# Norm statistics of the routing taken in the backward scan, and four places for the experts' y

**Trace summary.** One profiled execution on the slowest core, in us unless ns is written; L12 is line 12 of the kernel. 1 busy time (PEld: TensorE's weight loads), 2 busy tenths in 40 slices (PEclk: granted clock), 3 DMA queues, 4 the chain that ended last, 5 costly groups with the idle time before them and its releaser, 6 DMA issues. The chain is left out here.

```text
span 3660.8 us, 62471 instructions
## 1 busy us (share of the span) xinstructions
PE 3539.4 (97%) x15356; PEld 2082.3 (57%) x15356; DVE 3101.5 (85%) x5906; ACT 3137.6 (86%) x11858; POOL 2714.8 (74%) x2685
## 2 busy tenths in 40 slices
PE   7999999999999999999999999999897999999977
PEld 4555555555555555555555555555455777777655
DVE  5999999999999999999999999999375777777451
ACT  6999999999999999999999999999475777777651
POOL 4787877878777887878787788888464888888830
PEclk9999999999999999999999999999997999999989
DMA  1000000000000000000001000000001111211147
GB/s 47 1 1 1 13 1 1 13 1 1 1 13 1 1 13 1 1 1 13 1 1 30 1 1 1 1 1 1 1 4 37 59 56 56 59 57 56 43 164 258
DMA packets 72103, 92.66 MB, mean 25 GB/s; under 512 B 8315, under 2 KB 35970, under 8 KB 71746
## 3 DMA queue, kind: packets, MB, share of 16 engines
q1 hardware_dynamic: 66722, 85.40, 7.8%
q10 hardware_dynamic: 5024, 3.28, 0.3%
HBM read 79.75 MB, written 4.46 MB: 23 GB/s over the span
## 5 line engine op out<-in xcount | busy, mean ns | idle before, releaser
L483 POOL TENSOR_TENSOR a_s<-a_s,a_row_inv 128x1024 f32<-128x1024 f32 x512 | 973.6, 1902 | 471.4 <-DVE a_row_inv L568 471.4
L428 ACT ACTIVATE a_s<-a_ps_s,a_minus_top 128x64 f32<-128x64 f32 x4096 | 1186.6, 325 | 11.8 <-DVE a_minus_top L522 3.3
L309 PE MATMUL a_ps_s<-a_x_k,a_q_t 128*128 128x512 f32 x2048 | 967.4, 595 | 12.4 <-ACT a_s L428 11.0
L320 PE MATMUL a_ps_u<-a_a_t,x_tok 128*128 128x512 f32 x2048 | 963.7, 593 | 0.8 <-ACT a_u_t L405 0.8
L428 ACT ACTIVATION_READ_ACCUMULATOR a_s<-a_ps_s,a_minus_top 128x1 f32 x3584 | 783.0, 219 | 0.0
L555 DVE TENSOR_TENSOR a_a_t<-a_ps_t,a_c_t 128x512 f32<-128x512 f32 x1024 | 654.4, 681 | 59.0 <-PE a_ps_t L40 57.3
L489 POOL TENSOR_TENSOR a_half_sum<-a_s 128x512 f32<-128x512 f32 x512 | 653.8, 1277 | 0.4 <-POOL a_part_sum L493 0.4
L40 PEld LDWEIGHTS a_ps_t<-ident,a_s 128*128 128x128 f32 x4096 | 479.2, 141 | 272.9 <-issue 269.0
L522 DVE TENSOR_REDUCE a_minus_top<-a_ps_s 128x16 f32<-128x1024 f32 x512 | 595.0, 1162 | 10.5 <-PE a_ps_s L309 10.5
L320 PEld LDWEIGHTS a_ps_u<-a_a_t,x_tok 128*128 128x128 f32 x2048 | 359.2, 190 | 410.5 <-issue 405.3
L441 ACT ACTIVATE a_s<-a_s 128x1024 f32<-128x1024 f32 x512 | 547.0, 1068 | 2.8 <-POOL a_s L483 2.7
(11 more groups left out here) (257 smaller groups left out, 5124.2 us busy)
## 6 DMA issues: line engine op xcount, KB each, us to landing
m_reach<-sums SPq DMA_DIRECT2D x128, 256.0 KB, 3.1
r_ring_w<-in_L_ffn_weight SPq DMA_DIRECT2D x32, 1024.0 KB, 10.1
x_in<-in_x SPq DMA_DIRECT2D x8, 512.0 KB, 4.5
x_tok<-in_x SPq DMA_DIRECT2D x16, 256.0 KB, 5.8
c_c_t<-c_bc_t SPq DMA_DIRECT2D x32, 128.0 KB, 2.2
out<-r_u SPq DMA_DIRECT2D x8, 256.0 KB, 3.3
out<-r_u ACTq DMA_DIRECT2D x8, 256.0 KB, 3.8
r_y<-r_y_quad ACTq DMA_DIRECT2D x64, 2.0 KB
```

The lines of the kernel that those rows point to most:

```text
L309: last = nc.tensor.matmul(ps_s[:, t % 2, half * 512:half * 512 + 512], q_t[:, u % 2, j * P:(j + 1) * P], x_k[:, b % 2, half * 512:half * 5 ...
L320: last = nc.tensor.matmul(ps_u[:], x_tok[:, b % 2, i, :], a_t[:, u % 2, i, :], start=(i == 0), stop=(i == TILES - 1))
L428: last = nc.scalar.activation(s[:, t % RING, g * L:(g + 1) * L], ps_s[:, t % 2, g * L:(g + 1) * L], ACT.Exp, bias=minus_top[:, t % 2, g:g ...
L483: pool.tensor_tensor(view, view, row_inv[:, t % 2, :, None].to_broadcast([P, F, L]), ALU.mult).then_inc(scaled1, 1)
```

**Timings so far.**

- time, median of 3 runs (lowest to highest): 3668.79 us (3668.62 to 3671.15)
- profiled execution: its own time / its span: 3662.69 us / 3660.8 us
- busy over the span: PE, DVE, ACT, POOL: 97%, 85%, 86%, 74%
- mean granted TensorE clock: 0.984
- scans' last addition into `acc`: at 3473.1 us
- first instruction of the mixture's block: at 3475.35 us
- first `hidden` of the experts: at 3555.97 us
- last `y_bias`: at 3634.34 us

**Reference program.**

```python
# layer 1
t = t + _L1_attn_ref(_ln_t(t), ...)          # forward scan + backward scan
t = t + _L1_ffn_ref(_ln_t(t), ...)           # mixture of experts

def _ln_t(v, eps=1e-5):
    m = jnp.mean(v, axis=-1, keepdims=True)
    s = jnp.var(v, axis=-1, keepdims=True)
    return (v - m) / jnp.sqrt(s + eps)

def _L1_ffn_ref(x, gate_w, gate_b, weight1, weight2):     # E = 64 experts, K = 8, H = 512
    probs = jax.nn.softmax(x @ gate_w.T + gate_b, axis=1)  # over the tokens
    vals, idx = jax.lax.top_k(probs.transpose(0, 2, 1), K) # each expert takes 8 tokens
    pooled = ...                     # weighted sum of the expert's tokens
    h = gelu(pooled @ w1[e] + b1[e])
    out = h @ w2[e] + b2[e]
    # out, weighted again, is added to the tokens that were chosen
```

**Change tried.** In `scans`, VectorE takes `bn_stats` of a tile one step after its last addition, and `bn_aggr` a step later, into a lasting `mean_var`; two steps are added at the end of the loop. In `mixture`, `see` is gone, `root` waits for nothing but its own steps, `unit` is split two tiles to two, and every later step comes one step earlier. `y_quad` has four places in memory that `turned_c` used.

```diff
@@ scans
+            def see_row(i):
+                done = i - ITEMS // 2
+                _, b, c, _, _ = item(i)
+                dve.wait_ge(out_added, i + 1)
+                if done >= 2:
+                    dve.wait_ge(row_averaged, done - 1)
+                nc.vector.bn_stats(stats[:, i % 2], k["acc"][:, b * TILES + c, :]).then_inc(row_seen, 1)
+
+            def average_row(i):
+                done = i - ITEMS // 2
+                _, b, c, _, _ = item(i)
+                dve.wait_ge(row_seen, done + 1)
+                nc.vector.bn_aggr(k["mean_var"][:, b * TILES + c, :], stats[:, i % 2]).then_inc(row_averaged, 1)
-            for n in range(ITEMS + 3):
+            for n in range(ITEMS + 5):
...
+                if ITEMS // 2 <= n - 5 < ITEMS:
+                    average_row(n - 5)
+                if ITEMS // 2 <= n - 4 < ITEMS:
+                    see_row(n - 4)
@@ mixture
-    STEPS = GROUPS + 8
+    STEPS = GROUPS + 7
+    Y_PLACES = 4
-        y_quad, y = sb("y_quad", [P, 2, C]), sb("y", [P, SETS, 2 * C])
+        y_quad, y = turned_c[:, 0], sb("y", [P, SETS, 2 * C])
@@ TensorE
-                if 0 <= n - 2 < GROUPS:
-                    gate(n - 2)
-                s = at_step(n, 9)
+                if 0 <= n - 1 < GROUPS:
+                    gate(n - 1)
+                s = at_step(n, 8)
                 if s is not None:
                     turn_chosen(s)
-                if 0 <= n - 1 < GROUPS:
-                    turn_u(n - 1)
-                s = at_step(n, 10)
+                if n < GROUPS:
+                    turn_u(n)
+                s = at_step(n, 9)
                 if s is not None:
                     gather(s)
@@ ScalarE
             def unit(g):
                 act.wait_ge(ready, g + 1)
-                for i in range(1, GROUP):
+                for i in range(GROUP // 2, GROUP):
...
@@ GpSimd
             def root(g):
-                q = g % 2
-                pool.wait_ge(averaged, g + 1)
-                if g >= 2:
-                    pool.wait_ge(unit_first, g - 1)
-                    pool.wait_ge(unit_others, g - 1)
+                rows = slice(GROUP * g, GROUP * g + GROUP)
...
@@ VectorE
-            def see(g):
-                if g >= 2:
-                    dve.wait_ge(ready, g - 1)
-                if g >= 1:
-                    dve.wait_ge(averaged, g)
-                for i in range(GROUP):
-                    last = nc.vector.bn_stats(stats[:, g % 2, i, :], k["acc"][:, GROUP * g + i, :])
-                last.then_inc(seen, 1)
-                dve.wait_ge(seen, g + 1)
-                nc.vector.memset(pause[:], 0.0)
-                for i in range(GROUP):
-                    last = nc.vector.bn_aggr(mean_var[:, g % 2, i, :], stats[:, g % 2, i, :])
-                last.then_inc(averaged, 1)
-
             def unit(g):
                 dve.wait_ge(ready, g + 1)
-                nc.vector.tensor_scalar(u[:, GROUP * g, :], ...).then_inc(unit_first, 1)
+                for i in range(GROUP // 2):
+                    at = GROUP * g + i
+                    last = nc.vector.tensor_scalar(u[:, at, :], ...)
+                last.then_inc(unit_front, 1)
...
             def y_bias(q):
                 dve.wait_ge(y_made, q + 1)
-                if q >= 2:
-                    dve.wait_ge(y_moved[q % 2], 16 * 2 * QUAD * (q // 2))
-                nc.vector.tensor_tensor(y_quad[:, q % 2], ps_c[:, q % 2, 0:C], b2[:, q, :], ALU.add).then_inc(y_biased, 1)
+                if q >= Y_PLACES:
+                    dve.wait_ge(y_moved[q % Y_PLACES], 16 * 2 * QUAD * (q // Y_PLACES))
+                nc.vector.tensor_tensor(y_quad[:, q % Y_PLACES], ps_c[:, q % 2, 0:C], b2[:, q, :], ALU.add).then_inc(y_biased, 1)
```

More of the change, by code:

```diff
@@ L1043, in scans @@
         y0, y1, y3 = sb("y0", [P, HP]), sb("y1", [P, 2, HP]), sb("y3", [P, 2, HP])
+        stats = sb("stats", [P, 2, 6])
         square, mean, rstd = sb("square", [P, HP]), sb("mean", [P, 2]), sb("rstd", [P, 2])
@@ L1060, in scans @@
         squared, averaged, rooted = sem("squared"), sem("averaged"), sem("rooted")
+        row_seen, row_averaged = sem("row_seen"), sem("row_averaged")
         y_turned, y_copied, out_made, out_added = sem("y_turned"), sem("y_copied"), sem("out_made"), sem("out_added")
@@ L1394, in _ @@
                 i = n - 3
-                if i >= 0:
+                if 0 <= i < ITEMS:
                     side, b, c, slot, cols = item(i)
@@ L1444, in mixture @@
         u, u_t = sb("u", [P, ALL, C]), sb("u_t", [P, 2, GROUP * P])
-        stats, mean_var = sb("stats", [P, 2, GROUP, 6]), sb("mean_var", [P, 2, GROUP, 2])
-        rstd, shift = sb("rstd", [P, 2, GROUP]), sb("shift", [P, 2, GROUP])
+        rstd, shift = sb("rstd", [P, ALL]), sb("shift", [P, ALL])
         power, minus, eps = sb("power", [P, GROUP]), sb("minus", [P, GROUP]), sb("eps", [P, GROUP])
-        pause = sb("pause", [P, 1])
         gate_w, gate_t = sb("gate_w", [2 * E, C]), sb("gate_t", [C, 2 * E])
@@ L1460, in mixture @@
         gate_turned, gate_copied, b_turned, b_copied = sem("gate_turned"), sem("gate_copied"), sem("b_turned"), sem("b_copied")
-        seen, averaged, eps_added, turned_sign, rooted, ready = sem("seen"), sem("averaged"), sem("eps_added"), sem("turned_sign"), sem("rooted"), sem("ready")
-        unit_first, unit_others, u_turned, u_copied = sem("unit_first"), sem("unit_others"), sem("u_turned"), sem("u_copied")
+        eps_added, turned_sign, rooted, ready = sem("eps_added"), sem("turned_sign"), sem("rooted"), sem("ready")
+        unit_front, unit_back, u_turned, u_copied = sem("unit_front"), sem("unit_back"), sem("u_turned"), sem("u_copied")
         routed, biased, maxed, exped, inverted, scaled = sem("routed"), sem("biased"), sem("maxed"), sem("exped"), sem("inverted"), sem("scaled")
@@ L1466, in mixture @@
         h_made, h_copied, h_turned, h_biased, h_done = sem("h_made"), sem("h_copied"), sem("h_turned"), sem("h_biased"), sem("h_done")
-        y_made, y_biased, y_moved = sem("y_made"), sem("y_biased"), [sem("y_moved0"), sem("y_moved1")]
+        y_made, y_biased, y_moved = sem("y_made"), sem("y_biased"), [sem(f"y_moved{i}") for i in range(Y_PLACES)]
         returned, summed, stored = sem("returned"), sem("summed"), [sem("stored0"), sem("stored1")]
@@ L1476, in move @@
                 e = QUAD * q + r
-                queue.dma_start(y[E * par + e:E * par + e + 1, :, C * par:C * par + C], y_quad[PAD * r + par:PAD * r + B:2, q % 2, :]).then_inc(y_moved[q % 2], 16)
+                queue.dma_start(y[E * par + e:E * par + e + 1, :, C * par:C * par + C], y_quad[PAD * r + par:PAD * r + B:2, q % Y_PLACES, :]).then_inc(y_moved[q % Y_PLACES], 16)
         def rows_of(g):
@@ L1528, in turn_u @@
             def turn_u(g):
-                pe.wait_ge(unit_first, g + 1)
-                pe.wait_ge(unit_others, g + 1)
+                pe.wait_ge(unit_front, g + 1)
+                pe.wait_ge(unit_back, g + 1)
                 if g >= 2:
@@ L1611, in _ @@
                     back(n - 2)
-            for i in range(2):
-                pe.wait_ge(y_moved[i], 16 * 2 * QUAD * (QUADS // 2))
+            for i in range(Y_PLACES):
+                pe.wait_ge(y_moved[i], 16 * 2 * QUAD * (QUADS // Y_PLACES))
             spare = (ps_d, ps_a)
@@ L1633, in unit @@
                 act.wait_ge(ready, g + 1)
-                for i in range(1, GROUP):
-                    last = nc.scalar.activation(u[:, GROUP * g + i, :], k["acc"][:, GROUP * g + i, :], ACT.Identity,
-                                                bias=shift[:, g % 2, i:i + 1], scale=rstd[:, g % 2, i:i + 1])
-                last.then_inc(unit_others, 1)
+                for i in range(GROUP // 2, GROUP):
+                    at = GROUP * g + i
+                    last = nc.scalar.activation(u[:, at, :], k["acc"][:, at, :], ACT.Identity, bias=shift[:, at:at + 1], scale=rstd[:, at:at + 1])
+                last.then_inc(unit_back, 1)
             def u_copy(g):
@@ L1671, in _ @@
             for n in range(STEPS):
+                if n < GROUPS:
+                    unit(n)
                 if 0 <= n - 1 < GROUPS:
[L1673 to L1676, removed]
+                    bias(n - 1)
+                s = at_step(n, 8)
                 if s is not None:
                     chosen_copy(s)
-                if 0 <= n - 1 < GROUPS:
-                    u_copy(n - 1)
-                s = at_step(n, 6)
+                if n < GROUPS:
+                    u_copy(n)
+                s = at_step(n, 5)
                 if s is not None:
                     exps(s)
-                s = at_step(n, 11)
+                s = at_step(n, 10)
                 if s is not None:
@@ L1722, in root @@
             def root(g):
-                q = g % 2
-                pool.wait_ge(averaged, g + 1)
-                if g >= 2:
-                    pool.wait_ge(unit_first, g - 1)
-                    pool.wait_ge(unit_others, g - 1)
```

(31 more changed lines are left out.)

**After the run.** New time over old: 0.9984, so close to no change.

| | before | changed |
|---|---|---|
| time, median of 11 runs (lowest to highest) | 3668.53 us (3665.18 to 3671.15) | 3661.49 us (3656.02 to 3666.19) |
| profiled execution: its own time / its span | 3662.69 / 3660.8 us | 3656.02 / 3654.3 us |
| mean granted TensorE clock of that execution | 0.984 | 0.984 |

The ratio is 0.9984, with a 95% interval from 0.9977 to 0.9992: 7.0 us by the medians, and 3 to 8 us by the interval. Forecast were 3657 us, with a range of 3650 to 3665. The case that was given 0.82 was a gain of more than 0.2%; the measured one is 0.16% by the ratio and 0.19% by the medians, which is the case that was given 0.12. Both profiled executions lie at the fast end of their kernels: the changed kernel's is the fastest of its eleven, and the old kernel's is faster than all of its eleven.

What follows compares the result with a forecast made beforehand. Bounds: weight transfers in the experts part, the chain through u_t in routing, PE in the backward scan. The sum 3668.8 - 9.5 - 4 + 2 gave about 3657 us, range 3650 to 3665.

Steps and rivals of the forecast that it cites:

- The case that was given 0.82: Whole kernel: faster by over 0.2%, with a chance of 0.82.
- the case that was given 0.12: Whole kernel: time within 0.2% of the kernel before, with a chance of 0.12.
- the experts part: Tail after the weights land: four places give PE more lead, 2.5 to 3 quads at 3.5 us, 9 to 10 us saved.
- Routing: Last ten groups, 35.3 us: without VectorE's statistics between softmax steps, copy, gate and transpose are left; about 4 us saved.
- the scan: Backward scan: PE is full, so VectorE's added statistics should mostly fall into idle time; 1 us lost.
- the two gains: Forecast savings: 9.5 us in the experts part and 4 us in routing.
- the two losses: Forecast costs: 1 us for statistics in the scan and 1 us for two added steps at its loop's end.
- The strongest way to the other side: Scan: VectorE's additions delay PE, 64 times 0.5 us is 32 us, ending at about 3687 us; slower was given 0.06.
- The two steps at the end of the loop: End of the scan loop: the two added steps stand on the path and cost another 1 us.

**Why the direction was right and the sizes were not.**

The forecast was 3657 us, a gain of about 12 us; the median is 3661.49, a gain of 7.0 us. The main cause of the gain is the four places for y: alone in the old kernel they brought 4.9 us, and in the changed kernel the experts part is 6.6 us shorter up to the return (76.4 us instead of 83.0). Routing brought 3.0 us more, the scan cost nothing, and about 1 us came back in the return: -6.6 - 3.0 + 1.0 is -8.6 us in one execution of each kernel, at the edge of the measured 3 to 8 us. Runs with the same mean granted clock of 0.983 differ by 7.7 us (3659.8 against 3667.5 us on average). That the forecast came within 5 us is in part luck: the two gains were put 4 us too high, and the two losses, 2 us in the forecast, were hardly there, which makes up for half of it.

**The experts part: right in mechanism, mis-sized at 9.5 us.** The step said that the weight transfers end no earlier, that y_bias waits for moves that stand in line behind weight loads, and that four places let TensorE lead by two and a half more quads, so that 2.5 to 3 quads at 3.5 us go from the tail. The waits for moves fell from 47.4 to 26.0 us, and the lead grew, but by two quads: when the transfers end, three quads are left instead of five, and they take 9.1 us instead of 17.3. That the transfers end no earlier is so: their rate falls from about 380 GB/s some 63 to 64 us after the first hidden matmul in both kernels (to 69 GB/s from 3620 us on before, to 150 from 3618 us on in the changed kernel). That the moves stand in line behind the loads shows in the old kernel's chain, where a move takes 8.42 us while loads are outstanding and 1.97 us after them (start us, us, what):

```profile
3586.03 8.42 DMA r_y<-r_y_quad
...
3636.87 1.97 DMA r_y<-r_y_quad
```

What bounds the lead is the arrival of the weights: with eight places no wait for a move was left, TensorE waited for the weights instead, and the part took 70.2 us up to the last y_bias against 70.9 with four and 78.4 with two. A second bit was lost behind it: the last moves of y are issued one after the other by the queues, at 0.7 us each. The chain of the changed kernel near the end shows it.

```profile
3623.95 0.30 DVE r_turned_c L1809
3624.27 0.58 ACTq L1496
...
3629.42 1.97 DMA r_y<-r_turned_c
...
3631.53 3.75 PE r_ps_d L1639 x8
3635.28 2.64 PE r_ps_a L1639 x8
```

ScalarE's queue issues eight moves in a row from 3624.27 us on, for two quads that came 2.1 us apart, and from the last y_bias to the return it is 5.5 us instead of 4.6. So of the 8.2 us from the tail 0.9 are lost there, and 0.7 ahead of it: the thirteenth y_bias comes 61.8 us after the first hidden matmul, where before the eleventh came after 61.1 us. That leaves 6.6 us.

**Routing: 4 us expected, 2.9 found, and the step on its cause failed.** It said that VectorE's statistics between the softmax steps cost the time, and that the loop of copy, gate and transpose, which does not change, is left. That loop does set the pace after the change, but VectorE's statistics were not what kept it from doing so in the settled half, at the full clock: unit on ScalarE was, with three tiles in 1.26 us between a copy and the next transpose. With the split put back to one and three in the changed kernel, the settled half of routing (u_t copies 8 to 15) took 24.4 us as before; with the two-to-two split alone in the old kernel it took 23.1 us, exactly as with the whole change. So 1.3 us there are the split's, and the statistics' removal is worth nothing in it. In the three groups ahead of it (copies 5 to 8), 1.15 of 1.65 us come with the removal, so that the statistics were the smaller part of the 2.9 us. That part rests on one execution with the split put back (9.75 us), against 10.9 us with the statistics and the old split and 9.3 us with the whole change. In the first groups TensorE runs at its lower level (the gate product takes 2.07 us instead of 1.13), the loop takes 3.61 us in both kernels, and nothing is gained. ScalarE's row fits the Trainium skill, "ScalarE: Activation LUTs", section "What ACT_TABLE_LOAD costs": it gives 186 ns plus 0.833 ns per element and about 93 ns for each operand that points to one value per partition, and lets neighbours overlap by about 93 ns; its figures give 1.25 us for three tiles of 128 elements with two such operands and 0.86 for two, as an estimate. The trace agrees, with 1.26 and 0.88 us.

**The scan: 1 us expected, none found.** The step said that most of the new work of VectorE falls into its idle time. From the first to the last addition it is 654.7 us in both kernels, and 654.7 or 654.8 in all eight executions. The statistics, 0.26 and 0.17 us for each tile, fell into VectorE's idle time while TensorE was full (40.00 of 40 us). The strongest way to the other side, with VectorE's additions delaying TensorE in every item and 32 us lost, is refuted by the 654.7 us. **The two steps at the end of the loop: 1 us expected, about half of it found.** The mixture's block begins 2.8 us after the last addition instead of 2.3. The new split wins that back: the first unit takes ScalarE 0.85 us instead of 1.23, and the first u_t copy comes 10.7 us after the addition in both. With the split put back in the changed kernel it came after 11.1 and 11.2 us, and with the split alone in the old one after 10.4.

**Not in the forecast: the clock.** The two profiled executions differ by 6.5 us for reasons that partly have nothing to do with the change. In the first attention units TensorE was at its lower level for longer in the changed kernel. The windows (us, busy of PE, PEld, DVE, ACT and POOL, granted clock, DMA share, GB/s) of the kernel before,

```profile
33.00:60.00 27.00, 17.43 (x39) 6.46 (x38) 19.07 (x29) 22.27 (x99) 17.41 (x13) 0.94 0.01 2
```

of the changed kernel,

```profile
33.00:60.00 27.00, 19.16 (x31) 6.54 (x30) 15.32 (x23) 17.33 (x78) 14.50 (x11) 0.76 0.05 9
```

and of the kernel with four places alone, whose work up to the mixture is that of the kernel before:

```profile
33.00:60.00 27.00, 17.01 (x34) 6.19 (x34) 15.26 (x23) 18.46 (x86) 14.23 (x11) 0.87 0.08 13
```

The first attention sum came at 252.8 us before and at 257.4 to 259.0 us in all seven other executions, that with an unchanged attention and unchanged buffers included. So 4.8 us of lead of the old kernel's execution was chance. The other way, from the last copy of routing to the experts the changed kernel's execution was 2.7 us shorter: the gather ran at the higher level. The chain of the kernel before, at the gather and at the return,

```profile
3549.71 5.79 PE r_ps_d L1560 x32
...
3638.97 3.60 PE r_ps_d L1620 x8
3642.57 1.78 PE r_ps_a L1620 x8
```

and of the changed kernel, at the gather:

```profile
3550.81 3.85 PE r_ps_d L1579 x32
```

That was chance too: 18.8 or 18.9 us in six of the eight executions, and 16.1 in two, one of which had the split put back. The return is 1.0 us longer: its second eight matmuls took 2.64 us instead of 1.78, as TensorE came to its higher level later in it. With four places it took 22.7 to 23.0 us in all four executions, with two 21.7, 21.8 and once 22.8, and with eight 22.1, so that this cost is not shown to be the change's. Nor is a longer stand ahead of it shown to be its cause: TensorE had stood still for 5.5 us in the changed kernel and 4.7 before, but with eight places for 6.0, and the second eight matmuls then took 1.94 us; with the split alone it had stood still for 4.7, and they took 2.60. In the changed kernel's runs the time goes with the mean granted clock: 3656 to 3660 us at 0.983 and 0.984, 3661 to 3666 at 0.980 and 0.981.

**What to carry to other kernels.**

When small transfers stand in line behind large ones, more places for what they read let the engines run ahead, and the gain is counted in pieces of work left when the large transfers end: ask how far the large transfers themselves allow the lead, since with places enough that ends it. In a loop over several engines, add up each cycle (copy, unit, transpose; copy, gate, transpose) at both levels of TensorE's clock before naming one that sets the pace; here the second largest was only 0.25 us shorter. Where an execution's clock differs from the other's by more than the effect, compare stages that start and end on the same instructions, and do so over several executions, or compare runs that show the same mean granted clock.

**What the hardware showed unexpectedly.**

Ahead of routing's last transposes TensorE had done the same work at nearly the same pace and then stood still for the same time in both profiled executions, and yet it went on at different levels. The timeline of TensorE in the kernel before (start us, us, instruction, idle before it) has the transposes and the first part of the last gather at 1.2 GHz (a granted clock of 0.50 from 3547 to 3552 us),

```profile
3547.06 1.97 PE L40 MATMUL r_ps_c<-ident,r_chosen 128*128 128x128 f32 x8 [2.41 <-DVE r_chosen L1782]
3549.71 5.77 PE L1560 MATMUL r_ps_d<-r_turned_c,r_u 128*128 128x128 f32 x32 [0.69 <-ACT r_turned_c L1661]
```

and that of the changed kernel has both at 2.4 GHz:

```profile
3548.92 1.09 PE L40 MATMUL r_ps_c<-ident,r_chosen 128*128 128x128 f32 x8 [2.42 <-DVE r_chosen L1785]
3550.81 3.84 PE L1579 MATMUL r_ps_d<-r_turned_c,r_u 128*128 128x128 f32 x32 [0.80 <-ACT r_turned_c L1680]
```

The kernel with two places for y, whose routing is that of the changed kernel step for step (23.1 us in copies 8 to 15, and 2.41 us of standing still), also fell: its transposes took 1.63 us and its gather 6.17.

With the weight loads DMA moved 380 to 385 GB/s in each 10 us from 3565 to 3615 us of the changed kernel, with the DMA share at 1.05 or 1.06. The Trainium skill, "DMA: Bandwidth & Descriptors", section "Where 436 GB/s comes from", has about 358 GB/s, half of the 716 of a stack, as the limit of loads from HBM for one core. Here one core runs, the rate is above that, and the measurement decides.

Four moves of 2 KB took the SyncE queue 2.54 us to issue at the end of the old kernel, with no load outstanding. Between loads of 1 MB they took 3.1 to 3.2 us in the old kernel (3572 to 3609 us) and 3.7 to 4.8 us in the changed one (3570 to 3609 us); what makes them longer there is not shown.
